# A decoder layer's attention turn: the key gram, the scan, the query scores, the square roots and two silu passes take other places in their engines' programs

## What was changed

Instructions move, and nothing is computed otherwise. TensorE: the key gram of step a comes behind the projection of its values (from step 1 on). VectorE: the scan of step a goes from behind the key norms to ahead of the transposition set_t32 (from step 2 on), or ahead of the key norms (steps 0 and 1); the query scores of step f go from behind norm_out and set_t16 to ahead of norm_out (from step 2 on). ScalarE: the square roots come ahead of the squares of the queries (from step 1 on); the first silu pass over z, gate(f, 0), comes behind copy_out, and tap0(f, 3) behind set_u16 (from step 2 on); gate(f, 1) comes ahead of square_out.

```diff
--- before.py
+++ after.py
@@ -707,8 +707,11 @@
                 if b is not None:
                     merge64(b)
                 if a is not None:
-                    gram(a, 0)
+                    if a.it == 0:
+                        gram(a, 0)
                     project(a, 2)
+                    if a.it > 0:
+                        gram(a, 0)
                 if b is not None:
                     solve(b)
                     read_out(b)
@@ -876,25 +879,29 @@
                 tail = f is None and b is not None
                 if f is not None and f.it == 0:
                     gate(f, 0)
+                if f is not None and f.it > 0:
+                    roots(f, c)
                 if f is not None:
                     square_queries(f)
                 if f is not None and f.it == 0:
                     tap0(a, 0)
                     silu(f, 3)
-                if f is not None or c is not None:
+                    roots(f, c)
+                if f is None and c is not None:
                     roots(f, c)
                 if tail:
                     copy_weights(0, len(wt_all))
-                if f is not None and f.it > 0:
+                if f is not None and f.it == 1:
                     tap0(f, 3)
-                if f is not None and f.it == 1:
                     gate(f, 0)
                 if b is not None:
                     set_u16(b)
                 if f is not None and f.it > 1:
-                    gate(f, 0)
+                    tap0(f, 3)
                 if c is not None and not tail:
                     copy_out(c)
+                if f is not None and f.it > 1:
+                    gate(f, 0)
                 if f is not None and f.it > 0:
                     silu(f, 3)
                 if b is not None:
@@ -920,10 +927,10 @@
                     silu(a, 1)
                 if f is not None and f.it == 0:
                     sum_weights(1)
-                if b is not None:
-                    square_out(b)
                 if f is not None and a is not None:
                     gate(f, 1)
+                if b is not None:
+                    square_out(b)
                 if a is not None:
                     if a.it == 0:
                         tap0(a, 3)
@@ -1131,12 +1138,14 @@
                 tail = f is None and b is not None
                 if c is not None:
                     variance(f, c)
+                if tail:
+                    norm_out(f, c)
                 if f is not None and f.it == 1:
                     scores(f, 1)
-                if tail:
-                    norm_out(f, c)
                 if b is not None:
                     set_l16(b)
+                if f is not None and f.it > 1:
+                    scores(f, 1)
                 if f is not None and f.it == 1:
                     mean_weights()
                 if c is not None and not tail:
@@ -1148,7 +1157,6 @@
                     scores(f, 1)
                     taps(a, 0)
                 if f is not None and f.it > 1:
-                    scores(f, 1)
                     taps(f, 3)
                 if b is not None:
                     set_x32(b)
@@ -1156,6 +1164,8 @@
                     taps(f, 3)
                 if f is not None and 1 <= f.it <= 3:
                     quantise_weights(f.it - 1)
+                if a is not None and a.it >= 2:
+                    scan(a)
                 if b is not None:
                     set_t32(b)
                     set_x64(b)
@@ -1167,8 +1177,9 @@
                     query_eps(f)
                 if a is not None:
                     taps(a, 1)
+                    if a.it < 2:
+                        scan(a)
                     key_norms(a)
-                    scan(a)
                     scores(a, 0)
                 if b is not None:
                     gate_out(b)
```

More of the change, by code:

```diff
@@ L922, in one @@
                     sum_weights(1)
+                if f is not None and a is not None:
+                    gate(f, 1)
                 if b is not None:
                     square_out(b)
-                if f is not None and a is not None:
-                    gate(f, 1)
                 if a is not None:
```

## The computation

```python
qkvz = hidden_states @ W_qkvz
mixed = _causal_conv_silu(jnp.concatenate([q, k, v], axis=-1), conv_weight)   # 4 taps
q = _l2norm(q) * K ** (-0.5)
k = _l2norm(k)
def step(S, xs):
    S = S * jnp.exp(g_t)[..., None, None]
    pred = jnp.einsum('bhk,bhkv->bhv', k_t, S)
    delta = (v_t - pred) * beta_t[..., None]
    S = S + jnp.einsum('bhk,bhv->bhkv', k_t, delta)
    o_t = jnp.einsum('bhk,bhkv->bhv', q_t, S)
x = o * jax.nn.silu(zg)
x = x * jax.lax.rsqrt(mean(x * x) + EPS) * (1.0 + norm_weight)
return x.reshape(b_, t_, VALUE_DIM) @ W_out
```

## Baseline

| what | before |
| --- | --- |
| time, median of 3 runs | 334.43 us |
| the profiled execution, its own time | 333.75 us |
| its span on the slowest core | 332.0 us (the cores: 322.6 to 332.0) |
| mean granted TensorE clock, slowest core | 0.932 of full speed |
| TensorE busy | 279.4 us, 84% |
| VectorE busy | 218.3 us, 66% |
| ScalarE busy | 166.8 us, 50% |
| GpSimd busy | 120.1 us, 36% |

### Profiler output for the unedited kernel

The page is one execution under the profiler, slowest core; times in us unless marked ns, Lnnn a source line. Parts: engine busy times, 40 slices in busy tenths (PEclk is TensorE's granted clock), DMA queues, the critical chain, the costliest instruction groups (busy, mean ns, idle before and its releaser), DMA issues. The chain is left out here.

```text
span 332.0 us, 8114 instructions; the slowest of 8 cores (322.6 to 332.0 us)
## 1 busy us (share of the span) xinstructions
PE 279.4 (84%) x3066; PEld 225.3 (68%) x3066; DVE 218.3 (66%) x572; ACT 166.8 (50%) x455; POOL 120.1 (36%) x301
## 2 busy tenths in 40 slices
PE   7883987378999898898989998988987994998983
PEld 6773665367868767785878688667856773886752
DVE  0569497459777969795597659677955252042683
ACT  1631668322873485359327825853493272222733
POOL 8022484182575138352705550585027300000000
PEclk9998999567999999999979999999999896589999
DMA  6256862492383138225722742383112200000000
GB/s 161 88 131 204 172 212 34 69 227 61 43 251 82 22 71 220 67 33 109 221 35 25 193 133 29 55 225 81 29 15 64 33 3 2 2 0 0 3 0 32
DMA packets 60071, 28.51 MB, mean 86 GB/s; under 512 B 40800, under 2 KB 55552, under 8 KB 60032
## 3 DMA queue, kind: packets, MB, share of 16 engines
q1 hardware_dynamic: 59440, 27.80, 35.0%
q10 hardware_dynamic: 592, 0.20, 0.3%
HBM read 25.72 MB, written 2.26 MB: 84 GB/s over the span
## 5 line engine op out<-in xcount | busy, mean ns | idle before, releaser
L970 DVE SCALAR_TENSOR_TENSOR conv<-bank,taps_w,conv 128x254 f32<-128x254 f32 (+2 forms) x192 | 77.1, 471 | 4.8 <-ACT conv L760 4.6
L465 PE MATMUL bank<-xT,w_in 128*128 128x256 f32 x256 | 65.9, 405 | 5.2 <-ACT silu_z L783 2.4
L418 POOL TENSOR_TENSOR prod<-blk,inv 64x15 f32<-64x15 f32 (+7 forms) x120 | 35.2, 293 | 67.4 <-DMA blk<-a_scratch 58.6
L465 PEld LDWEIGHTS bank<-xT,w_in 128*128 128x128 f32 x256 | 49.5, 203 | 13.1 <-DVE conv L970 2.6
L760 ACT ACTIVATE conv<-bank,taps_w 128x256 f32<-128x256 f32 x62 | 25.8, 468 | 58.7 <-PE bank L465 58.7
L420 POOL TENSOR_TENSOR inv<-inv,prod 64x15 f32<-64x15 f32 (+7 forms) x120 | 38.1, 317 | 9.4
L393 POOL TENSOR_TENSOR diag<-ident,beta 128x1024 f32<-128x1024 f32 x8 | 15.2, 1896 | 53.2 <-DVE W L980 50.9
L773 ACT ACTIVATE mixed<-conv 128x512 f32<-128x512 f32 x32 | 20.0, 625 | 26.0 <-DVE conv L970 25.9
L470 PE MATMUL bank<-w_in,xT 128*128 128x512 f32 x64 | 31.8, 620 | 0.0
L632 PE MATMUL bank<-wo,xgT 128*128 128x256 f32 x128 | 29.7, 385 | 2.3 <-ACT xgT L816 2.3
L632 PEld LDWEIGHTS bank<-wo,xgT 128*128 128x128 f32 x128 | 23.7, 190 | 6.1 <-ACT xgT L816 3.2
(11 more groups left out here) (191 smaller groups left out, 483.4 us busy)
## 6 DMA issues: line engine op xcount, KB each, us to landing
w_in<-L_attn_W_qkvz SPq DMA_DIRECT2D x16, 512.0 KB, 8.0
w_in<-L_attn_W_qkvz SPq DMA_DIRECT2D x16, 256.0 KB, 4.9
egb<-eg_scratch SPq DMA_DIRECT2D x16, 256.0 KB, 8.6
wo<-L_attn_W_out SPq DMA_DIRECT2D x8, 512.0 KB, 4.7
a_scratch<-AT SPq DMA_DIRECT2D x32, 32.0 KB, 1.7
U<-u_scratch SPq DMA_DIRECT2D x32, 32.0 KB, 2.1
w2s<-L_ffn_w SPq DMA_DIRECT2D x1, 704.0 KB, 10.6
w1s<-L_ffn_w SPq DMA_DIRECT2D x1, 640.0 KB, 8.1
```

The source lines that it names most:

```text
L418: pool.tensor_tensor(pr, col, row, ALU.mult).then_inc(inv_step, 1)
L465: last = nc.tensor.matmul(bank[j % 2][:, i * TOK:(i + 1) * TOK], w_in[f.par][:, k, tile_of(j, i), :], xT[:, k, :], start=(k == 0), stop=(k ...
L970: dve.scalar_tensor_tensor(out=z[:, seqs, s:T], in0=y[:, seqs, 0:T - s], scalar=taps_w[:, TAPS - 1 - s, ch:ch + 1], in1=z[:, seqs, s:T], o ...
```

## A guess before measuring

The prediction took attention turns to be bound by the loop through the DMA queue, about 29.8 us instead of 30.3; six turns save 3 us, clock effects offset, giving 331 us, 8 times in 10 between 323 and 337.

## Measured

Slower: a run takes 2.2% more time than it did.

The changed kernel took 342.88 us, the median of 4 runs (341.2 to 353.48), beside 335.32 us for the kernel before. The ratio is 1.0221, with a 95% interval of 1.0146 to 1.0297: slower by about 2%. (The ratios leave out executions, and the stretches further down leave out cores, in which a die of the chip ran at a lower clock; the medians do not.)

A forecast was written before the change was run, and what follows sets the result against it.

The forecast's parts named there:

- The key gram's hole: In attention turns TensorE's key gram waits 1.20 us for the silu of the keys; the values projection was to fill this.
- The scan's new place is early for its data: Scan and transposition come behind egb's landing, 18.7 us from AT; with 11.3 us to AT's end, turns become about 29.8 us.
- Six turns save 0.5 us each: Attention turns fall from 30.3 us undisturbed to about 29.8 us; six turns save 3 us.
- The slower clock behind the new idle place: TensorE's new idle place at the 64-wide product was to offset the gain from less frequent slow clock behind the gram.
- The strongest way to the other side: egb lands later than reckoned, and longer idle time lowers the clock in each turn at about 1.3 us, making 338 us.

## Looking back

### Why the prediction was wrong

The prediction was 331 us with a range of 323 to 337 us; the kernel took 342.9 us, slower by 2.2%. The main cause is the move of the scan: ahead of the transposition it delays the 64-wide product that TensorE needs next, most where it waits for its decays egb, and in the first two steps it delays the key norms. With all scans put back behind the key norms, and the rest of the change kept, the time was 336.03 us beside 336.24 us for the kernel before. With only the scans of steps 2 to 7 moved, in the kernel before, it was 349.77 us, a ratio of 1.041.

- *The key gram's hole is filled, and this saves time: right.* The 1.20 us of idle time ahead of the gram and the gram's slow clock are gone. With the scan put back behind the key norms, turns at full clock took 29.2 us, not 30.3; this 1.1 us is the worth of all the other moves together, and the gram's share was not measured apart.
- *The scan's new place is early for its data (egb, the decays), and the turn becomes a loop through the DMA queue of 29.8 us: right in mechanism, and close in size on some cores.* The prediction had egb land 15.5 to 16 us after the key scores, and 11.3 us from the transposition's end to the key scores' end. On core 0, in the two turns whose scans waited for egb at both ends, these were 15.0 and 15.4 us, and 11.9 us; the turns took 29.7 and 30.1 us. Its turns whose scans did not wait took 29.2 to 29.3 us at full clock. The 11.3 us was too small as a rule: it was 10.8 us plus the time that a four-column tensor_scalar behind the transposition took, and GpSimd stretched that from 0.17 us to as much as 4.05 us. The prediction also took 7.9 us, the median of two transfers, as the longest; before the change the second took 8.6 us, and egb landed 17.3 us after the key scores. That slip did no harm, as the landing came earlier in the changed kernel.
- *Six turns save 0.5 us each, and nothing else counts: this is the step that failed.* The middle term came out, 2.2 us in five turns, but partly by luck: it is the mean of turns from 28.6 to 34.4 us, and not of turns of 29.8 us. The start, which the sum left out, lost 4.7 us on the mean core. There the key norms used to fill VectorE's wait for the first egb, and now come behind the scan, and behind GpSimd. Moving just the scans of steps 0 and 1 in the kernel before cost 2.9 us there and 0.9% in all. The scan of step 2 costs in the start too: TensorE idled 2.2 to 3.2 us at the 64-wide product behind it on every core, and with the scans of steps 0 and 1 alone put back the start stayed at 101.0 us, as this scan now waited for egb. The two passes over the feed-forward weights, 2 us in each of the turns of steps 2 to 4, also stand ahead of the transposition, and leave the scan less idle time there, or none. The turn from which the prediction was reckoned has no such passes.
- *The slower clock behind the new idle place is offset by fewer falls behind the gram: wrong.* TensorE's clock was 0.50 to 0.56 for 6.8 us in the turn of 34.4 us on the slowest core, where a fall behind the gram had cost 1.2 us. The turns at a low mean clock were 6 of 40, against 4 before, but they took 31.6 to 34.4 us, against 31.5. They fall on different cores, and the slowest core sets the time. Queuing egb ahead of the weights, which takes most of the waits away, brought the ratio from 1.022 to 1.004.
- *Left out altogether: GpSimd.* Its diag product is released by the scan. Moved with it, it holds VectorE's small tensor_scalars for 9.0 us on the mean core, 0.75 us before; with the scans put back it was 0.9 us. In the turns of steps 3 and 4 the hold lengthened the path from the transposition to the key scores by its full length at full clock. How much of the 9.0 us reaches the end was not isolated. With only the later scans moved in the kernel before, the hold was 1.8 us and the loss 4.1%, so it is not what the loss rests on there.
- *The strongest way to the other side was egb later and a low clock in each turn, 338 us.* The kind of loss is the right one. In the two longest turns, of 34.4 us on two cores, egb did land late, 16.1 and 17.4 us after the key scores; in all others from the scan of step 3 on it landed after 13.2 to 15.9 us. The long turns were fewer and longer than that, and joined by the start's loss.

Open is why the early scans alone make the clock fall in more of the later turns (16 of 40), and where the 1.1 us of the rest behind the sixth turn went.

### What to carry to other kernels

An instruction moved into an engine's idle place must have its data by then, and must be done before what stands behind it is wanted. Compare its arrival with the next instruction's release, in the first turns and in the turns with extra work too, not in one typical turn. Ask also what the moved instruction releases on other engines: here the scan took GpSimd's product with it, out of a harmless place into one where it stops VectorE. On a nearly full TensorE, count an idle place at its own length and at the slow clock that can follow it, and take the slowest core rather than the mean.

### What the hardware showed

- A VectorE tensor_scalar on 128x4 elements can take 4.05 us beside GpSimd. It began at 147.40 us, ahead of both of GpSimd's long products (147.68 and 149.54 us, 1.89 us each), and ended with the second. A GpSimd product of 0.63 us, from 147.11 us on, was running when it began. So it did not get in between the GpSimd instructions that followed, although it had begun before them. In another place it took 3.86 us in the same manner. VectorE's key scores ran beside the same product at their usual 1.66 us.
- The hold goes the other way too: a GpSimd product of 0.28 us took 2.13 us while the scan ran, and about 0.95 us beside each pass over the feed-forward weights.
- The hold was passed on undiminished: from the transposition's end to the key scores' end VectorE took 10.82 us plus the time of the held tensor_scalar (0.73 to 4.05 us), in all 13 such stretches of the turns of steps 3 and 4 that ran at full clock.
- Idle time of 2.79 us on TensorE was followed by 6.8 us at 0.50 to 0.56 of full clock, and 1.3 us in two pieces, in the kernel with all scans put back, by a stretch at 0.55 in about half of the turns. The same idle time did not always bring the clock down: on two cores with the same two pieces it stayed at 1.00 throughout.
